# Edge units of 3, 3 and 11 in the three passes of the mixer, in place of 3, 5 and 9

## The chip, the cores and the metric

The kernel runs on one core of a Trainium2 chip. The metric is the device time of one execution in microseconds (us); lower is better. Before the change the median of three runs is 14417.6 us (14405.98 to 14417.92).

The core's engines run side by side, each through its own queue in order, and meet at semaphores: TensorE (PE in the rows, PEld its weight loads), VectorE (DVE), ScalarE (ACT), GpSimd (POOL) and SyncE (SP), which issues transfers.

## The reference, cut to what matters

6250 nodes of 256 features go through a graph layer, a mixer and a recurrent layer. The 206250 edges (each node with itself among them) are sorted by target node.

```python
xn = layernorm(x)
# graph layer
scores = h_src @ a_s + h_tgt @ a_t
ex = exp(scores - segment_max(scores, tgt)[tgt])
agg = segment_sum(h_src * (ex / segment_sum(ex, tgt)[tgt]), tgt)
gnn = project(h + agg)
# mixer: 4 layers of linear attention and a feed-forward block
for i in range(4):
    y = y + linear_attention(layernorm(y))
    y = y + gelu(layernorm(y) @ W1 + b1) @ W2 + b2
x = x + gnn + y
x = x + lstm_with_prefix_and_suffix_sums(layernorm(x))
```

Graph layer and mixer both start from `xn` and do not depend on each other.

## The kernel before

The nodes lie as 50 tiles of 125 rows; the mixer takes two tiles (250 rows) in a step, so 25 steps make a pass over the nodes. Each of the four mixer layers makes three passes. Pass 1 (`pass_a`) forms keys, values and the context; pass 2 (`pass_b`) forms queries and the attention product; pass 3 (`pass_c`) is the feed-forward block. Between passes PE, ACT, DVE and SP meet at a barrier; POOL doesn't take part in it.

The graph layer's edge sums ride along in these passes. Each of 125 partitions has 1650 edges in sorted order, and goes through them one after the other with a running maximum, a running denominator (`eden`) and a running weighted row (`ecar`). The edges are cut into units. Two units of 9 edges (`U0`) come ahead of the first layer; after that each step of a pass, the last one excepted, takes up one unit, with `UNITS[which]` edges in pass `which`. That is 24 units a pass and 17 edges over the three passes of a layer's step. `UC`, the largest unit, sizes the tiles, `UL` is the sum.

A unit goes through the engines like this:

- POOL (`edge_gather`, L420 to L428) waits until the unit's slot is free (there are four slots, `NSLOT`), and issues one indirect gather for each edge (L426): 125 rows of `node_tab`, one a partition. After the first gather it copies the next unit's indices (`edge_index`, L416, `UC` columns). POOL runs through all units in order and is held only by the slots.
- DVE (`max_found`, `max_parted`, `max_ready`, L430 to L457) takes up the landed unit: L437 waits for its gathers, L438 scans the maxima.
- ACT (`edge_weigh`, L460 to L474) takes exponents and scales the unit's rows, one instruction an edge (L473).
- DVE (`edge_sum`, L476 to L508) one step later scans the denominators (L484), then adds up the rows with two multiply-adds an edge (L495, one for each half of 128 features), each from the one before, and copies the last row to `ecar` (L508). The three parts of the next unit's maximum are laid between the edges: behind the edges 0, 1 and 2 where a unit has 3, behind the edges 1, 2 and 3 where it has more.
- SP (`edge_store`, L513 to L516) stores the unit to `edge_tab`; the landing of that store frees the slot.

The order on DVE in a step: the step's norm (and in pass 2 the query's softmax parts), then the edges (`edges(which, s, unit)`, the sum of unit s-1 and the maximum of unit s), then the residual of step s-1 (`resid_dve`, L623 on), which waits for PE's product of that step. In pass 3 the residual lets PE write the next product (`m_res`).

```python
def unit_place(layer, which, unit):
    slot, rnd, nth = unit
    n, ahead = UNITS[which], sum(UNITS[:which])
...
for j in range(n):                    # edge_gather, POOL
    pool.indirect_dma_start(eb[s][:, j, 0:HW], None, node_tab, ...).then_inc(e_got[s], 16)
    if j == 0:
        edge_index(pool, (u + 1) % (2 * NSLOT), c0 + n)
...
at = 1 if n > 3 else 0                # edge_sum, DVE
```

Of the kernel before, what the change touches and what calls it, by code (L numbers as in the profile page):

```python
# [42 lines left out]
EC = E // R  # L43
NSLOT = 4
NSTEP = NS - 1
UNITS = (3, 5, 9)
UC, UL = max(UNITS), sum(UNITS)
HW = D + 2
EW = D + 3
# [29 lines left out]
# [4 lines that stand above are left out]
    first = layer * (NSTEP * UL) + nth * n + (2 * U0 + NSTEP * ahead)  # L83
# [5 lines left out]
def gps_kernel(nc, x, src, dst, gnn_w, gnn_b, mag_b, attn_w, wq, wk, wv, wo, bo, g1, b1n, w1, b1, w2, b2,  # L89
# [17 lines left out]
    with top:  # L107
# [59 lines left out]
        with ExitStack() as mid:  # L167
# [229 lines left out]
            with ExitStack() as ctx:  # L397
# [306 lines left out]
                def _(pool):  # L704
# [11 lines left out]
                    def pair_units(layer, which):  # L716
                        with pool.Fori(0, NSTEP // (2 * NSLOT)) as i:
                            for u in range(2 * NSLOT):
                                edge_gather(pool, u, unit_place(layer, which, (u % NSLOT, i * 2 + u // NSLOT, i * (2 * NSLOT) + u)))

                    with pool.Fori(0, DEPTH) as layer:
                        for which in range(len(UNITS)):
                            pair_units(layer, which)
# [1071 lines left out]
```

## Time and profile before

| what | value |
|---|---|
| median of the runs | 14417.6 us |
| the profiled execution, its span | 14425.7 us |
| mixer, read off the forty slices | about 300 to 3490 us |
| PE busy over the span | 12650.9 us (88%) |
| DVE busy over the span | 6842.5 us (47%) |
| ACT busy over the span | 6802.9 us (47%) |
| POOL busy over the span | 2877.4 us (20%) |

The page gives no time for the profiled execution but its span from the first to the last instruction. The shares are of the whole span, three quarters of which is the recurrence at the end; what concerns the mixer is read in windows of it. "Idle before" in a row is the time in which the engine stood still ahead of the instruction, and behind the arrow what ended it: `issue` is time in which nothing shown was waited for, `POOLq` and `DVEq` are the engine's own sequencer at a semaphore.

### The profile page before, as it was taken

How to read it: one execution, taken by the hardware profiler on the slowest of the kernel's cores; microseconds unless marked ns; L12 is line 12 of the kernel's file. 1: busy time of each engine (PE TensorE's matmuls, PEld its weight loads, DVE VectorE, ACT ScalarE, POOL GpSimd, SP SyncE). 2: the span in 40 equal slices, each digit the busy share in tenths (PEclk: the TensorE clock that was granted, in tenths of full speed). 3: DMA queues.
4: the chain of work that ended last, by engine and by line, in shares of the span. 5: the costliest groups of instructions: out<-in, count | busy, mean ns of one | idle time of the engine just before them, and what ended most of it. 6: DMA issues, size and time to landing. Idle time of an engine off the chain costs nothing. (4 is left out here: it accounts for less than half of the span.)

```text
span 14425.7 us, 1970254 instructions
## 1 busy us (share of the span) xinstructions
PE 12650.9 (88%) x904808; PEld 11223.3 (78%) x904808; DVE 6842.5 (47%) x48363; ACT 6802.9 (47%) x42405; POOL 2877.4 (20%) x4598
## 2 busy tenths in 40 slices
PE   3697878878699999999999999999999999999998
PEld 2585766756588888888888888888888888888886
DVE  5868677775533333333333333333333333333335
ACT  2474655655144444444444444444444444444443
POOL 5675757667000000000000000000000000000000
PEclk7898998988899999999999999999999999999998
DMA  4454545545200000000000000000000000000000
GB/s 91 128 152 120 148 128 143 136 129 145 94 3 3 2 2 2 3 2 2 2 3 2 2 3 2 2 3 3 2 2 2 3 2 2 3 2 2 3 2 20
DMA packets 692140, 542.16 MB, mean 38 GB/s; under 512 B 545207, under 2 KB 595929, under 8 KB 679740
## 3 DMA queue, kind: packets, MB, share of 16 engines
q1 hardware_dynamic: 469456, 315.98, 8.8%
q0 software_dynamic: 221600, 223.50, 6.6%
q10 hardware_dynamic: 934, 0.99, 0.0%
q8 instruction: 57, 0.93, 0.0%
q14 instruction: 93, 0.76, 0.0%
HBM read 286.02 MB, written 252.14 MB: 37 GB/s over the span
## 5 line engine op out<-in xcount | busy, mean ns | idle before, releaser
L1510 PE MATMUL p_g<-ring,wh 128*32 128x16 f32 x800000 | 8099.8, 185 | 663.2 <-DVE ring L1613 401.0
L1510 PEld LDWEIGHTS p_g<-ring,wh 128*32 128x32 f32 x800000 | 7487.6, 109 | 1438.2 <-DVE ring L1613 1134.2
L1551 ACT ACTIVATE cell<-p_g 128x3 f32<-128x3 f32 x12500 | 2180.9, 174 | 5594.6 <-PE p_g L1510 5594.6
L1606 DVE CUSTOM_DVE_ANT_1 cj<-cell 128x4 f32<-128x4 f32 x12500 | 2038.6, 163 | 5732.3 <-ACT cell L1551 5732.3
L1648 POOL COPY hist<-ring 128x6 f32 x2501 | 475.3, 190 | 10239.6 <-POOLq L1647 10239.6
L426 POOL DMA_INDIRECT eb<-node_tab,eidx x1650 | 2128.2, 1290 | 1013.6 <-POOLq L424 587.6
L1484 PE MATMUL p_g<-xq,idn 128*32 128x24 f32 (+3 forms) x80032 | 1614.8, 189 | 61.6 <-PEq L1497 15.3
L1484 PEld LDWEIGHTS p_g<-xq,idn 128*32 128x32 f32 x80032 | 1254.7, 110 | 231.6 <-issue 15.5
L1613 DVE SCALAR_TENSOR_TENSOR ring<-og,p_g 128x1 f32<-128x1 f32 x6250 | 969.1, 155 | 631.9 <-ACT p_g L1555 1.8
L1555 ACT ACTIVATE tc<-cell 128x1 f32<-128x1 f32 x6250 | 1219.9, 195 | 0.0
L1555 ACT ACTIVATE p_g<-cell 128x1 f32<-128x1 f32 x6250 | 1089.4, 174 | 0.0
L1559 ACT ACTIVATE og<-p_g 128x1 f32<-128x1 f32 x6250 | 1071.9, 171 | 2.1 <-PE p_g L1510 1.8
L1606 DVE DVE_READ_ACCUMULATOR2_ANT cell<- 128x1 f32 x12500 | 1030.2, 82 | 0.0
L1559 ACT ACTIVATE p_g<-p_g 128x1 f32<-128x1 f32 x6250 | 1020.8, 163 | 0.0
L1613 DVE SCALAR_TENSOR_TENSOR ring<-p_g,tc 128x1 f32<-128x1 f32 x6250 | 992.0, 159 | 0.1
L495 DVE SCALAR_TENSOR_TENSOR eb<-eb,exb 125x128 f32<-125x128 f32 x2720 | 788.8, 344 | 0.0
L823 PE MATMUL p_o<-x 128*125 128x256 f32 x3200 | 707.5, 379 | 7.2 <-PEq L820 7.2
L836 PE MATMUL p<-x 128*128 128x250 f32 x3200 | 701.0, 377 | 12.6 <-PEq L829 11.0
L473 ACT ACTIVATE eb<-eb,exb 125x256 f32<-125x256 f32 x1650 | 690.3, 497 | 35.8
L836 PEld LDWEIGHTS p<-x 128*128 128x128 f32 x3200 | 612.2, 192 | 86.8 <-issue 14.8
L823 PEld LDWEIGHTS p_o<-x 128*125 128x125 f32 x3200 | 592.8, 188 | 93.5 <-issue 8.7
L1491 PE MATMUL p_g<-wh 128*32 128x96 f32 x10000 | 501.2, 257 | 0.0
(224 smaller groups left out, 7731.8 us busy)
## 6 DMA issues: line engine op xcount, KB each, us to landing
edge_tab<-eb SPq DMA_DIRECT2D x98, 1019.8 KB
edge_tab<-eb SPq DMA_DIRECT2D x96, 566.6 KB
edge_tab<-eb SPq DMA_DIRECT2D x96, 339.9 KB
eb<-node_tab,eidx POOLq DMA_INDIRECT x1650
xp_tab<-xo SPq DMA_DIRECT2D x50, 500.0 KB, 2.6
xq<-xp_tab SPq DMA_DIRECT2D x1251, 8.0 KB, 1.7
xq<-xp_tab SPq DMA_DIRECT2D x1250, 12.0 KB, 1.7
edge_tab<-eb SPq DMA_DIRECT2D x98, 118.4 KB
```

Of the source, the lines that this page charges most:

```text
L426: pool.indirect_dma_start(eb[s][:, j, 0:HW], None, node_tab, bass.IndirectOffsetOnAxis(ap=eidx[u][:, j:j + 1], axis=0)).then_inc(e_got[s], 16)
L473: a = act.activation(eb[s][:, j, 0:D], eb[s][:, j, 0:D], ACT.Copy, scale=exb[:, s, n + j:n + j + 1])
L495: dve.scalar_tensor_tensor(eb[s][:, j, half[h]], before, exb[:, s, j:j + 1], eb[s][:, j, half[h]], ALU.mult, ALU.add).then_inc(s_dve, 1)
L823: m = pe.matmul(p_o[0:R, j * D:(j + 1) * D], gt[:, gb_, m_, j * R:(j + 1) * R], w2s[:, m_, :], start=(m_ == 0), stop=(m_ == FC - 1))
L836: m = pe.matmul(p6[r][:, h * SR:(h + 1) * SR], w1s[:, k, m_ * 128:(m_ + 1) * 128], ht[:, b, k, :], start=(k == 0), stop=(k == KC - 1))
L1484: m = pe.matmul(to[32 * q:32 * q + 32, :, :, 0:W // 4], idn[:, 32 * q:32 * q + 32], xq[h][:, :, c0:c1].unsqueeze(3).broadcast_to([128, HB[ ...
L1510: m = pe.matmul(to[32 * q:32 * q + 32], wh[:, k, D * q + 32 * c:D * q + 32 * c + 32], ring[:, (s - 1) % TS, k:k + 1].broadcast_to([128, w] ...
L1551: act.activation(cell[:, s, k, 0:6:2], gate_at(h, u, k)[:, :, 0], ACT.Tanh).then_inc(l_s[k], 1)
L1555: return act.activation(to, cell[:, (s + 1) % TS, k, 5:6], ACT.Tanh)
L1559: return act.activation(to, gate_at(h, u, 2 + k)[:, :, 0], ACT.Tanh)
L1606: dve.tensor_tensor_reduce(cj[:, k, :].rearrange("p (a b) -> p a b", a=2), cell[:, s, k, 0:4].rearrange("p (a b) -> p a b", a=2), cell[:, ...
L1613: dve.scalar_tensor_tensor(ring[:, s, k:k + 1], gate, 1.0, th, ALU.add, ALU.mult).then_inc(l_h[turn((s + 1) % TS)[0]][k], 1)
```

## The change

One constant differs. Pass 2 takes units of 3 edges and pass 3 units of 11; pass 1 keeps 3. `UL` stays 17, so `U0` stays 9 and the number of units stays; `UC` becomes 11, and the tiles sized by it grow (`eb`, `eidx`, `emax`, `eden`, `eab`, `exb`), as does the copy of indices. By `at`, pass 2's units take the order of a unit of 3.

```diff
-UNITS = (3, 5, 9)
+UNITS = (3, 3, 11)
 UC, UL = max(UNITS), sum(UNITS)
```

## Rows read from the trace of the kernel before

**Rows 1.** Busy by stretch, second layer, passes 1 to 3: length, engines, PEclk, DMA, GB/s
```profile
1127.60:1263.50 135.90, 118.63 (x707) 103.05 (x706) 126.26 (x595) 88.14 (x264) 86.17 (x89) 1.00 0.49 125
1300.10:1515.60 215.50, 138.37 (x524) 105.12 (x523) 201.64 (x748) 97.22 (x220) 144.95 (x134) 0.84 0.50 133
1566.80:1878.00 311.20, 311.20 (x1502) 274.95 (x1501) 200.92 (x836) 230.20 (x482) 256.37 (x208) 1.00 0.59 157
```

**Rows 2.** Groups by line, POOL, 1497.1 to 1868.0 us (pass 3, second layer)
```profile
L426 POOL DMA_INDIRECT eb<-node_tab,eidx x216 | 286.9, 1328 | 77.7 <-issue 59.7 <-POOLq L424 17.3 <-POOLq L422 0.3
L416 POOL COPY eidx<-srci 125x9 int32 x24 | 8.0, 332 | 0.2
```

**Rows 3.** Groups by line, POOL, 3101.1 to 3470.0 us (pass 3, last layer)
```profile
L426 POOL DMA_INDIRECT eb<-node_tab,eidx x216 | 285.3, 1321 | 79.5 <-issue 60.3 <-POOLq L424 18.7 <-POOLq L422 0.3
```

**Rows 4.** Timeline, POOL, one unit late in pass 3: start, length, [idle before]
```profile
1853.56 1.22 POOL L426 DMA_INDIRECT eb<-node_tab,eidx  x1 [0.31 <-issue]
...
1858.32 1.25 POOL L426 DMA_INDIRECT eb<-node_tab,eidx  x1 [0.30 <-issue]
1859.87 1.80 POOL L426 DMA_INDIRECT eb<-node_tab,eidx  x1 [0.30 <-issue]
...
1863.49 1.21 POOL L426 DMA_INDIRECT eb<-node_tab,eidx  x1 [0.30 <-issue]
...
1868.05 1.21 POOL L426 DMA_INDIRECT eb<-node_tab,eidx  x1 [0.30 <-issue]
```

**Rows 5.** Timeline, DVE, the sum beside that unit
```profile
1856.32 0.15 DVE L437 COPY emax<-emax 125x1 f32<-125x1 f32 x1 [5.08 <-DMA eb<-node_tab,eidx]
...
1857.87 2.71 DVE L495 SCALAR_TENSOR_TENSOR eb<-eb,exb 125x128 f32<-125x128 f32 x10
1860.61 0.29 DVE L508 COPY ecar<-eb 125x256 f32<-125x256 f32 x1
```

**Rows 6.** Timeline, POOL, a gather in pass 3 of the third layer
```profile
2601.45 3.33 POOL L426 DMA_INDIRECT eb<-node_tab,eidx  x1 [0.30 <-issue]
```

**Rows 7.** Timeline, DVE, beside that gather
```profile
2600.99 2.71 DVE L495 SCALAR_TENSOR_TENSOR eb<-eb,exb 125x128 f32<-125x128 f32 x10
```

**Rows 8.** Waits, DVE, 1708 to 1874 us: total, times, longest
```profile
DVE emax L437 <- DMA eb<-node_tab,eidx: 33.4, 10, 5.1
```

**Rows 9.** Timeline, POOL, the first unit of pass 3, second layer
```profile
1497.12 1.23 POOL L426 DMA_INDIRECT eb<-node_tab,eidx  x1 [2.13 <-POOLq L424]
...
1509.66 1.24 POOL L426 DMA_INDIRECT eb<-node_tab,eidx  x1 [0.30 <-issue]
```

**Rows 10.** Timeline, DVE, late in pass 2 and first take-up in pass 3
```profile
1490.57 0.29 DVE L508 COPY ecar<-eb 125x256 f32<-125x256 f32 x1
...
1537.53 0.15 DVE L437 COPY emax<-emax 125x1 f32<-125x1 f32 x1
```

**Rows 11.** Timeline, DVE, a unit's sum in pass 2 and the residual behind it
```profile
1398.89 0.22 DVE L484 TENSOR_TENSOR_SCAN eden<-exb,eden 125x5 f32<-125x5 f32 x1
...
1402.46 0.29 DVE L508 COPY ecar<-eb 125x256 f32<-125x256 f32 x1
1402.67 0.74 DVE L628 TENSOR_TENSOR y<-y,p_o 125x256 f32 x2
```

**Rows 12.** Timeline, DVE, a unit's sum in pass 1
```profile
1201.98 0.22 DVE L484 TENSOR_TENSOR_SCAN eden<-exb,eden 125x3 f32<-125x3 f32 x1
...
1204.35 0.29 DVE L508 COPY ecar<-eb 125x256 f32<-125x256 f32 x1
```

**Rows 13.** Timeline, PE, the attention product of that step of pass 2
```profile
1398.63 3.40 PE L792 MATMUL p_o<-x 128*125 128x256 f32 x8
```

**Rows 14.** Busy by half microsecond in pass 2, columns as in rows 1
```profile
1342.50:1343.00 0.50, 0.47 (x3) 0.07 (x1) 0.50 (x3) 0.24 (x2) 0.20 (x2) 1.00 0.29 118
...
1347.00:1347.50 0.50, 0.00 (x0) 0.00 (x0) 0.50 (x2) 0.00 (x0) 0.15 (x1) 0.50 0.87 162
...
1353.50:1354.00 0.50, 0.50 (x3) 0.38 (x3) 0.47 (x2) 0.50 (x2) 0.50 (x1) 0.75 0.82 125
```

## The prediction

> **What bounds the kernel now.** I read the page's forty slices first: the mixer, the part that the change touches, lies between 300 and 3490 us of the 14425.7 us span; behind it comes the recurrence, which no edge unit reaches. Then the busy time by stretch for the three passes of one layer [rows 1], each stretch 22 steps long (from one unit's weighted sum to that of the 22nd after it). Pass 1 takes 135.9 / 22 = 6.18 us a step and pass 2 215.5 / 22 = 9.80; in both the reader sees VectorE (DVE) busy for 93 to 94% of the stretch and TensorE (PE) with gaps. Pass 3 takes 311.2 / 22 = 14.15 us a step, and there PE is busy for all 311.2 of 311.2 us. So passes 1 and 2 go by DVE, pass 3 by PE; that alone says that edges cost time in pass 2 and nothing in pass 3.
>
> The second look is at GpSimd (POOL), which issues one gather for each edge of a unit, in order, through all passes, up to four units ahead (four slots). In pass 3 of the second layer its 216 gathers are busy 286.9 us and idle 77.7 us, of which only 17.3 us is waiting for a semaphore (one wait for a slot at the start); the rest is 0.30 us of issue behind each [rows 2]. The last layer's pass reads the same [rows 3]. The timeline shows the pace: gathers of 1.21 us start 1.52 us apart (1863.49 to 1868.05 is three of them), and the unit that starts at 1853.56 is followed by the next at 1868.05, 14.49 us later [rows 4]. POOL is thus working without a break on units that take it as long as PE's step. It lives on a lead: the first unit of the pass has its last gather issued by 1509.66 + 1.24 = 1510.90 and DVE takes it up at 1537.53, 26.6 us later [rows 9, 10]; near the end DVE waits for it (a unit's last gather ends 0.31 us before 1853.56 [rows 4], DVE takes it up 3.1 us later, at 1856.32, after 5.08 us of waiting [rows 5]), and 10 of the waits in the pass's second half are for a gather, 33.4 us in all [rows 8]. Pass 3 already ends on POOL's pace.
>
> One more thing sets that pace. In each unit one gather is long: 1859.87 takes 1.80 us in place of 1.21 [rows 4]. It begins inside the run of ten multiply-adds that end DVE's sum (2.71 us from 1857.87, copy of the carry to 1860.90 [rows 5]) and ends 0.77 us after that copy. The gather at 1858.32, 0.45 us into the run, is not held (1.25 us). Another, 0.46 us into such a run, is held for 3.33 us [rows 6, 7].
>
> **The change, part by part.** The total of 17 edges a step stays; two leave pass 2 and two join pass 3. Pass 1, the two units ahead of the first layer (9 edges each) and everything outside the mixer stay.
>
> Pass 2, DVE. From the eden scan to the end of the carry copy a unit of 5 takes 1398.89 to 1402.75 = 3.86 us [rows 11], one of 3 takes 1201.98 to 1204.64 = 2.66 us [rows 12]: 1.20 us a step to gain, the ceiling. Next late is PE's attention product, which the residual behind the sum waits for: in this step it ends at 1398.63 + 3.40 = 1402.03 [rows 13], 0.64 us before the residual's start at 1402.67 [rows 11], so this step gains 0.64. That is a half-clock step. The clock's mean of 0.84 over the pass [rows 1] is 32% at 0.5 and 68% at 1.0; I take 0.68 x 1.20 + 0.32 x 0.64 = 1.02 us a step (ends 0.64 and 1.20). ScalarE and POOL get less to do there and are hidden.
>
> Pass 2 counts only up to where POOL's work for pass 3 starts, since pass 3 ends by POOL. The first gather of pass 3 starts at 1497.12 after a wait [rows 9]; its slot is that of the unit whose carry copy ends at 1490.86 [rows 10], the 21st of the pass's 24, plus 6.26 us until its store has landed. So the start moves forward by 21 x 1.02 = 21.4 us a layer. A smaller store may land sooner, by at most these 6.26; I count none.
>
> Pass 3, POOL: two more gathers, 2 x 1.52 = 3.04 us a unit. Next, DVE's closing run gets four more multiply-adds: from the start of ten to the copy behind them it is 1860.61 - 1857.87 = 2.74 us [rows 5], 0.27 each and 1.1 for four. The gather that is held is held to the run's end, and once POOL sets the pace its place in the run is fixed, for DVE's sum starts on the landing of POOL's own last gather. So the hold grows by 1.1 too. From the unit above: 14.49 + 3.04 + 1.1 = 18.6; from the pass's mean with its copies of the indices, (286.9 + 77.7 - 17.3 + 8.0) / 24 = 14.80 [rows 2], 18.9. I take 18.7. Bounds: no growth of the hold, 17.7; another gather caught (below), 20.2.
>
> PE's 14.15 a step is then 4.5 us short of POOL's unit. The lead, 26.6 less the 3.1 us that a landing takes, is 23.5 us and is used up after some six units, in place of about 14 (24 less the 10 that wait). DVE in pass 3 is busy 200.9 / 22 = 9.1 us a step and 1.1 more, ScalarE 230.2 / 22 = 10.5 us, and not over 11/9 of it, 12.8, after [rows 1]: both below 18.7. Slots: a unit's slot is free some 12 us after DVE takes up the next (1860.90 - 1856.32, 1.1 more, and 6.26 for a store), and POOL wants it two units (37 us) on. So none of these comes up; the cover that goes is the lead.
>
> The first two units of a pass are gathered while DVE is still in pass 2 or between passes: before 1510.90 + 0.30 - 1497.12 = 14.08, after 17.1 each [rows 9]. Sum of POOL's stretch, first gather to the first of the next layer: before 1868.05 - 1497.12 = 370.9; after 2 x 17.1 + 22 x 18.7 = 445.6; +74.7 us a layer. Behind the last gather two sums of DVE are 1.1 longer, but PE, no longer late, starts its last products sooner; between 0 and +2.2 a layer, I take 0.
>
> A layer: +74.7 - 21.4 = +53.3; four layers +213 us. The profiled span of 14425.7 is 8 us above the median of the runs, 0.06%; I add the difference to the median: 14417.6 + 213 = 14631 us, 1.5% slower.
>
> **A rule to weigh.** The Trainium skill, "SBUF — State Buffer", section "Who interferes with whom", says that VectorE operations with two SBUF inputs and GpSimd operations that read SBUF exclude each other, the lock being kept for one whole instruction. The trace agrees that a gather waits on VectorE, but not on the length: the holds of 1.80 and 3.33 us [rows 4, 6] outlast a multiply-add (0.27 us apart) several times and end with the run. By the page's length a hold would be short and would not grow, which is the first rival; by the trace's it grows, which is the forecast.
>
> **Rivals.** *Hold does not grow (0.12).* If a gather were let in between two multiply-adds, at a distance from its start and not at the run's end, the unit would be 14.5 to 14.8 and 3.04, about 17.7: 22 x 4 x 1.0 = 88 us less, 14543. For it: the gather 0.45 us into a run passed. Against: every long gather read here ends with a run.
>
> *The earlier gather is caught (0.10).* The gathers at 0.45 us (passed) and 0.46 us (held) lie on the two sides of an edge. If the earlier one is held in each unit, the hold is 3.33 + 1.1 - 1.21 = 3.22 in place of 1.80 + 1.1 - 1.21 = 1.69: unit 20.2, 22 x 4 x 1.5 = 132 us more, 14763. Against it: in the waiting half of pass 3 the 1.80 kind is the rule.
>
> *The lead lasts, faster (0.05).* If POOL's lead covers the longer units, pass 3 stays at PE's 14.15 us and only pass 2's gain of 24 x 1.02 is left: 4 x 24.5 = 98 us, 14320. It decides at 14.15 + 23.5 / 22 = 15.2 us a unit, 1.38 us a gather. For it: PE's full busy row. Against: 1.52 us a gather without any hold, and waits on gathers already at 9 edges.
>
> *PE falls to the half clock in pass 3 (0.02).* In pass 2 a PE idle from 1342.97 (0.47 us busy in the half microsecond from 1342.5) was at 0.50 by 1347.0 and back at 1.00 within 1353.5 to 1354.0 [rows 14]. Gaps of 4.5 us may do so in pass 3; 6.75 us at half clock lose 3.4 us, and 14.15 + 3.4 = 17.5 still fits under 18.7. Only a clock at half throughout would bind: 28.3 a step, 22 x 4 x 9.6 = 845 us more, 15476.
>
> **How the numbers follow.** The forecast has 0.68; its own range, unit 18.4 to 19.0 and pass 2 at 0.64 to 1.20, is 14590 to 14680. The remaining 0.03 is for gains and losses that cancel. For 8 in 10 the range reaches to the hold that does not grow, with pass 2's full ceiling (21 x 4 x 0.18 = 15 us), and to the caught gather for most units: 14520 to 14750. What a measurement can tell from no change is 0.2%, 29 us. Faster is the lead's 0.05; within 0.2% the 0.03; slower the other four cases, 0.92.
>
> **What would show it.** In pass 3 of the new profile: POOL's wait for a slot gone; units 18.6 to 18.9 us apart; one gather a unit of 2.8 to 3.1 us ending 0.77 us behind a carry copy; DVE waiting on gathers in some 18 of 24 units; PE no longer full. In pass 2: steps of 8.6 to 9.2 us and more waits ahead of the residual. Wrong would be pass 3 steps near 14, holds that stay at 1.8, or a pass 2 that keeps 9.8.

## The result, and the profile after

The kernel with units of 3, 3 and 11 edges takes 14644.4 us (median of 4 runs, 14640.5 to 14644.9); the kernel before takes 14415.6 us beside it (4 runs, 14406.0 to 14417.9). The ratio is 1.0159, 95% interval 1.0147 to 1.0172: slower by 229 us. The forecast was 14631 us, range 14520 to 14750.

The page of the profile after, its first lines:

```profile
span 14638.7 us, 1970258 instructions
PE 12719.0 (87%) x904808; PEld 11244.6 (77%) x904808; DVE 6832.8 (47%) x48363; ACT 6788.1 (46%) x42405; POOL 2935.1 (20%) x4598
```

They tell almost nothing: POOL is busy for a fifth of the span. The stage has to be read by itself. Busy time by stretch for the three passes of the second layer, columns as in [rows 1], whose lines these answer to, again 22 steps each:

```profile
1184.40:1320.90 136.50, 119.35 (x711) 103.77 (x712) 126.80 (x598) 88.16 (x264) 84.56 (x88) 1.00 0.48 125
1354.90:1550.40 195.50, 130.77 (x524) 99.06 (x523) 176.32 (x660) 79.34 (x176) 93.06 (x91) 0.87 0.35 91
1601.10:1991.80 390.70, 341.20 (x1513) 291.21 (x1513) 226.82 (x923) 245.85 (x529) 320.24 (x249) 0.94 0.58 155
```

The reader is to see three things. Pass 1 is as it was (6.20 us a step). Pass 2 went from 9.80 to 195.5 / 22 = 8.89 us a step. Pass 3 went from 14.15 to 390.7 / 22 = 17.76 us, and PE, which filled it to the last microsecond before, now stands idle for 49.5 us of it. POOL is busy for 320.2 us, and of the 70.5 us left nearly all is the 0.30 us of issue behind each gather: POOL is the row that is full, though its busy share reads 82% and PE's 87%.

POOL's groups by line in pass 3, first gather to the first of the next layer, as [rows 2] (columns: instructions | busy, mean ns | idle before, and what ended it):

```profile
L426 POOL DMA_INDIRECT eb<-node_tab,eidx x265 | 364.0, 1374 | 84.0 <-issue 67.5 <-POOLq L424 11.0 <-POOLq L422 5.5
L416 POOL COPY eidx<-srci 125x11 int32 x24 | 5.1, 214 | 0.2
```

The 264 gathers of the pass (the window's last one is the next layer's) came to be 48 more and each 46 ns longer in the mean. What the mean hides is in the timeline. POOL, one unit late in pass 3, beside [rows 4], and then DVE's sum beside it, as [rows 5]:

```profile
1943.85 1.21 POOL L426 DMA_INDIRECT eb<-node_tab,eidx  x1 [0.30 <-POOLq L422]
...
1948.49 1.21 POOL L426 DMA_INDIRECT eb<-node_tab,eidx  x1 [0.30 <-issue]
1950.01 3.09 POOL L426 DMA_INDIRECT eb<-node_tab,eidx  x1 [0.30 <-issue]
1953.40 1.21 POOL L426 DMA_INDIRECT eb<-node_tab,eidx  x1 [0.30 <-issue]
...
1962.49 1.21 POOL L426 DMA_INDIRECT eb<-node_tab,eidx  x1 [0.30 <-issue]
...
1968.66 2.82 POOL L426 DMA_INDIRECT eb<-node_tab,eidx  x1 [0.30 <-issue]
```

```profile
1946.63 0.15 DVE L437 COPY emax<-emax 125x1 f32<-125x1 f32 x1 [7.64 <-DMA eb<-node_tab,eidx]
...
1948.25 3.75 DVE L495 SCALAR_TENSOR_TENSOR eb<-eb,exb 125x128 f32<-125x128 f32 x14
1952.04 0.29 DVE L508 COPY ecar<-eb 125x256 f32<-125x256 f32 x1
```

One unit takes POOL 1962.49 - 1943.85 = 18.64 us, eleven gathers of which one is held. The held one starts 1.76 us into a run of fourteen multiply-adds and ends at 1953.10, 0.77 us behind the end of the copy at 1952.33, the same distance as before. DVE waits 7.64 us for the unit whose last gather POOL has just issued. All such waits of the pass (total, times, longest), against 33.4 us in 10 in the second half before [rows 8]:

```profile
DVE emax L437 <- DMA eb<-node_tab,eidx: 140.1, 20, 8.0
```

So the sum in the trace is this. POOL's stretch of pass 3 was 372.5, 370.9 and 372.8 us in the first three layers, and is 450.0, 448.0 and 451.9: +77.9 in the mean. Pass 2, from POOL's first gather of it to the first of pass 3, was 241.5, 243.6, 241.9 and 242.6 us in the four layers and is 223.6, 221.6, 221.6 and 221.4: -20.3. Four times 57.6 is 230 us, of the 229 measured.

### The profile page after: what moved, and what is told of

The parts are those of the page before. It is cut to its first block and busy times, and to the rows that moved or that the text cites. A ratio compares the mean times of both kernels' runs of the same rounds, so it can differ in the third digit from the quotient of the medians.

```text
span 14638.7 us, 1970258 instructions
## 1 busy us (share of the span) xinstructions
PE 12719.0 (87%) x904808; PEld 11244.6 (77%) x904808; DVE 6832.8 (47%) x48363; ACT 6788.1 (46%) x42405; POOL 2935.1 (20%) x4598
## 5 line engine op out<-in xcount | busy, mean ns | idle before, releaser
L426 POOL DMA_INDIRECT eb<-node_tab,eidx x1650 | 2200.2, 1333 | 1182.1 <-POOLq L424 703.3
L1484 PE MATMUL p_g<-xq,idn 128*32 128x24 f32 (+3 forms) x80032 | 1614.8, 189 | 62.5 <-PEq L1497 15.5
L823 PE MATMUL p_o<-x 128*125 128x256 f32 x3200 | 782.5, 407 | 17.8 <-PEq L820 12.2
L823 PEld LDWEIGHTS p_o<-x 128*125 128x125 f32 x3200 | 642.5, 204 | 138.4 <-issue 31.5
L610 PE MATMUL p_t<-idn,z_m 125*128 125x125 f32 x1200 | 209.5, 303 | 477.0 <-PEq L607 474.5
```

The source lines that it names most:

```text
L426: pool.indirect_dma_start(eb[s][:, j, 0:HW], None, node_tab, bass.IndirectOffsetOnAxis(ap=eidx[u][:, j:j + 1], axis=0)).then_inc(e_got[s], 16)
L823: m = pe.matmul(p_o[0:R, j * D:(j + 1) * D], gt[:, gb_, m_, j * R:(j + 1) * R], w2s[:, m_, :], start=(m_ == 0), stop=(m_ == FC - 1))
L1484: m = pe.matmul(to[32 * q:32 * q + 32, :, :, 0:W // 4], idn[:, 32 * q:32 * q + 32], xq[h][:, :, c0:c1].unsqueeze(3).broadcast_to([128, HB[ ...
```

## The experiments

Two theories stood after this. **Hold:** a gather that is caught waits for the end of the whole run of multiply-adds, so eleven edges cost POOL twice a unit, 3 us of gathers and 1 us of hold. **Gathers only (rival):** the hold is a length of its own, or follows from POOL's rate, and the eleven gathers explain all. A second question was whether units of other sizes, without the hold, would be worth their shorter pass 2. Ratios are against the kernel before on the same chip (14407.3, 14407.8 and 14406.9 us in the three groups of runs).

**e1_gather: only the gathers.** The kernel before with two more gathers in each unit of pass 3, into a tile that nobody reads; DVE waits for eleven and sums nine.

```
+ EXTRA = 2
...                                       # not shown: the tile spare, the count that DVE waits for
+ for j in range(more):                    # more = EXTRA in pass 3
+     pool.indirect_dma_start(spare[s][:, j, :], None, node_tab, ...).then_inc(e_got[s], 16)
```

> The kernel before (3, 5, 9), with two more gathers behind the nine of each unit of pass 3; they fetch rows that the unit has already and land in a tile that nobody reads, and VectorE waits for all eleven. VectorE's sums, ScalarE and PE keep 9 edges. If POOL's gathers set pass 3 (theory): unit 14.5 to 14.8 + 3.04 = 17.6 us, hold unchanged at 1.8 to 2.1 us, stretch 2 x 17.1 + 22 x 17.6 = 421 us in place of 371, +50 a layer, 14618 us (14590 to 14640). If it is the edges' work on VectorE, ScalarE or PE's clock that made the changed kernel slow (rival): no change, 14416 us within 0.2%.

Measured: 14617.0 us, ratio 1.0148 (1.0131 to 1.0165). POOL's groups by line, pass 3 of the second layer:

```profile
L429 POOL DMA_INDIRECT eb<-node_tab,eidx x217 | 282.1, 1300 | 65.9 <-issue 54.9 <-POOLq L427 6.3 <-POOLq L425 4.8
L434 POOL DMA_INDIRECT spare<-node_tab,eidx x48 | 60.7, 1264 | 14.6 <-issue 14.6
```

An extra gather costs (60.7 + 14.6) / 48 = 1.57 us of POOL. The unit is 17.6 us in the mean, the stretch 424 us, 52 more than before; four times 52 is 208 of the 210 us measured. With the sum left at nine edges the held gather stays at 1.8 to 2.1 us in most units. The gathers alone are thus worth 210 us; what is left of the 450 us stretch, 26 us a layer or 1.07 a unit, goes with the sum's two edges.

**e2_long: only the longer run.** The kernel before with four more multiply-adds, into a tile that nobody reads, at the end of each sum of nine edges.

```
+ if n > 5:
+     for q in range(4):
+         dve.scalar_tensor_tensor(idle[:, half[q % 2]], eb[s][:, n - 1, half[q % 2]], ..., ALU.mult, ALU.add)
```

> The kernel before (3, 5, 9), with four more multiply-adds at the end of VectorE's sum in units of 9 edges, into a tile that nobody reads: the closing run has fourteen in place of ten, the gathers stay nine. If the held gather is held to the run's end (theory): the long gather of a unit grows by 1.1 us, to 2.8 to 3.1 late in pass 3, the unit from 14.6 to 15.7 us, past PE's 14.15, and the stretch from 371 to about 385 us: +14 a layer, 14470 us (14440 to 14500). If the hold has another cause (rival): long gathers stay at 1.8 to 2.1 us and the time within 0.2% of 14416 us, since VectorE has room in pass 3 and only two sums a layer lie behind the last gather (+9 us in all).

Measured: 14476.7 us, ratio 1.005 (1.0034 to 1.0067): 69 us lost with not one gather more. The timeline of POOL late in pass 3, and DVE's beside it:

```profile
1863.89 1.21 POOL L427 DMA_INDIRECT eb<-node_tab,eidx  x1 [0.30 <-issue]
1865.40 3.11 POOL L427 DMA_INDIRECT eb<-node_tab,eidx  x1 [0.30 <-issue]
1868.82 1.21 POOL L427 DMA_INDIRECT eb<-node_tab,eidx  x1 [0.30 <-issue]
```

```profile
1863.67 2.71 DVE L496 SCALAR_TENSOR_TENSOR eb<-eb,exb 125x128 f32<-125x128 f32 x10
1866.30 1.13 DVE L512 SCALAR_TENSOR_TENSOR idle<-eb,exb 125x128 f32<-125x128 f32 x4
1867.46 0.29 DVE L516 COPY ecar<-eb 125x256 f32<-125x256 f32 x1
```

The gather that took 1.80 us before takes 3.11, ending 0.76 us behind the copy. The copy starts 3.79 us after the run's start, where it was 2.74 [rows 5], 1.05 later; the other 0.26 us of the hold come from the gather's start, 1.73 us into the run and not 2.00. POOL's stretch of pass 3 is 388.3 us in the mean (389.2, 389.8, 386.0), 16.3 more than before; four times that is 65 of the 69 us. Against the rival this is the decisive row, since POOL has the same nine gathers as before.

**e3_break: the run broken up.** The changed kernel with a copy of one element behind each edge in the long run.

```
+ if n > 5 and 4 <= j < n - 1:
+     dve.tensor_copy(brk[:, UC + j:UC + j + 1], brk[:, j:j + 1])
...                                       # not shown: the tile brk and its first values
```

> The changed kernel (3, 3, 11), with a copy of one element a partition laid on VectorE behind each edge from the fifth to the last but one in units of more than 5 edges. If an instruction of another kind ends a run for POOL (theory): the hold of 2.8 to 3.1 us goes to 1.2 to 1.4, the unit to 16.8 + 0.2 = 17.0 us, the stretch to 2 x 17.1 + 22 x 17.0 = 408 us from 450, -40 a layer, 14484 us (14460 to 14530). If the gather is held until the sum as a whole ends, whatever stands in it (rival): holds and units grow by the copies' 0.5 us, 14644 + 44 = 14690 us.

Measured: 14508.4 us, ratio 1.0072 (1.0055 to 1.0088); 101 us above the kernel before on its chip, where the changed kernel was 229 above it on another: 128 us less, by adding work to DVE. POOL's groups by line in pass 3, and its timeline late in it:

```profile
L427 POOL DMA_INDIRECT eb<-node_tab,eidx x264 | 327.6, 1241 | 87.0 <-issue 70.8 <-POOLq L425 13.8 <-POOLq L423 2.4
```

```profile
1860.56 1.22 POOL L427 DMA_INDIRECT eb<-node_tab,eidx  x1 [0.31 <-issue]
1862.08 1.21 POOL L427 DMA_INDIRECT eb<-node_tab,eidx  x1 [0.30 <-issue]
1863.60 1.36 POOL L427 DMA_INDIRECT eb<-node_tab,eidx  x1 [0.30 <-issue]
```

DVE beside it, a part of the run:

```profile
1861.45 0.14 DVE L500 COPY brk<-brk 125x1 f32<-125x1 f32 x1
1861.52 0.60 DVE L496 SCALAR_TENSOR_TENSOR eb<-eb,exb 125x128 f32<-125x128 f32 x2
1862.04 0.14 DVE L500 COPY brk<-brk 125x1 f32<-125x1 f32 x1
...
1863.28 0.60 DVE L496 SCALAR_TENSOR_TENSOR eb<-eb,exb 125x128 f32<-125x128 f32 x2
1863.91 0.29 DVE L511 COPY ecar<-eb 125x256 f32<-125x256 f32 x1
```

The gather of 1862.08 begins within the broken run and takes 1.21 us. In this unit only the one that meets the last pair is held, to 1864.96, again 0.76 us behind the carry's copy, and that costs 0.15. The mean falls from 1374 to 1241 ns, the unit to 17.1 us, the stretch to 415.6 in the mean (413.5, 414.7, 418.5). That is 34.4 us less than the changed kernel's 450.0, four times which is 138, against some 128 measured. It missed its expected 14484 by 24 us: the stretch was put at 408, without the wait for a slot at the pass's start, which is in POOLq L425's 13.8 us.

**e4_spread: the run broken up without new work.** The changed kernel, with the three groups of small operations on the coming unit's maximum put behind edges 1, 4 and 7 of a long unit, not 1, 2 and 3.

```
- if coming and j == at + 1:
+ if coming and j == at + (3 if n > 5 else 1):
- if coming and j == at + 2:
+ if coming and j == at + (6 if n > 5 else 2):
```

> The changed kernel (3, 3, 11), with the three parts of the next unit's maximum behind edges 1, 4 and 7 of a long unit in place of 1, 2 and 3: same instructions, no run of multiply-adds longer than six. Theory: a gather held in a run of six is let in at its end, which costs 0 to 0.8 us a unit in place of 1.7: unit 17.0 to 17.6 us, 14644 - 100 = 14540 us (14500 to 14590). If small operations with two inputs from SBUF are no break (rival), the hold lasts to the end of the sum as before and the time stays at 14644 within 0.2%.

Measured: 14539.0 us, ratio 1.0092 (1.0075 to 1.0109). POOL's groups by line in pass 3:

```profile
L426 POOL DMA_INDIRECT eb<-node_tab,eidx x264 | 333.7, 1264 | 86.7 <-issue 70.8 <-POOLq L424 13.8 <-POOLq L422 2.1
```

Runs of six multiply-adds in place of one of fourteen: units of 17.3 to 17.4 us. The time is 132 us above the kernel before on its chip, so moving two groups of operations that were there anyway gives 97 of e3's 128 us back. The trace also says what the hold ends with. A held gather late in pass 3, and DVE beside it:

```profile
1865.92 1.68 POOL L426 DMA_INDIRECT eb<-node_tab,eidx  x1 [0.30 <-issue]
```

```profile
1864.85 1.66 DVE L495 SCALAR_TENSOR_TENSOR eb<-eb,exb 125x128 f32<-125x128 f32 x6
1866.42 0.17 DVE L457 TENSOR_TENSOR eab<-eab,emax 125x11 f32<-125x11 f32 x1
1866.51 1.66 DVE L495 SCALAR_TENSOR_TENSOR eb<-eb,exb 125x128 f32<-125x128 f32 x6
```

The gather ends at 1867.60, 1.09 us behind the end of the second run of six (1866.51), while the third is under way; 34 held gathers of this trace end behind such an operation. In the changed kernel it was 1953.10 - 1952.00 = 1.10, and in e2 1.08, there with the carry's copy behind the run. So the hold goes with the run and not with that copy, and one small operation of 0.17 us with two inputs is enough to end it.

**e5_3_4_10 and e6_3_4_10_break: one edge moved in place of two**, without and with the copies of e3.

```
- UNITS = (3, 5, 9)
+ UNITS = (3, 4, 10)
```

> Units of 3, 4 and 10. Theory: pass 3's unit is 14.6 + 1.52 + 0.55 = 16.7 us, still past PE's 14.15; stretch 2 x 15.6 + 22 x 16.7 = 399 us from 371; pass 2 gains half of what it did with 3 edges, about 10 us a layer: +18 a layer, 14407 + 70 = 14477 us (14450 to 14500). If the cost of the changed kernel set in only at 11 edges (rival, a limit that 10 does not reach), the gain of pass 2 alone is left: 14367 us.

> Units of 3, 4 and 10 with the one-element copies between the edges of long units. Theory: without the hold the unit is 15.3 + 0.25 = 15.5 us; stretch 2 x 15.6 + 22 x 15.5 = 372 us as before the change, and POOL's start into pass 3 is 10 us earlier: -9 a layer, 14407 - 38 = 14369 us (14350 to 14395), faster than both. If the copies do no more than to take part of the hold away where it is longest (rival), the unit stays at 16 us or more and the time at or above 14407 us.

Measured: 14497.3 us, ratio 1.0062 (1.0048 to 1.0075), and 14403.6 us, ratio 0.9996 (0.9987 to 1.0005). POOL's groups by line in pass 3 of e5, then of e6, then DVE's waits for gathers in e6:

```profile
L426 POOL DMA_INDIRECT eb<-node_tab,eidx x240 | 325.3, 1355 | 78.3 <-issue 64.8 <-POOLq L424 12.3 <-POOLq L422 1.2
```

```profile
L427 POOL DMA_INDIRECT eb<-node_tab,eidx x240 | 298.5, 1244 | 81.4 <-issue 67.0 <-POOLq L425 13.9 <-POOLq L423 0.5
```

```profile
DVE emax L438 <- DMA eb<-node_tab,eidx: 59.3, 16, 6.0
```

The mechanism holds at the third size (median units of 16.6 us with the hold, 15.6 without), but both came out later than expected, e5 by 20 us and within its range, e6 by 35, and e6 is not told apart from the kernel before. In e6 the stretch was put at 372 and is 383: POOL stands some 9 us for a slot at the pass's start (in POOLq L425's 13.9), which I had left out, and the unit is 0.1 longer; four times 11 is more than the whole miss. DVE still waits for 16 gathers: the lead of four slots doesn't cover 15.6 us a unit.

**e7_3_5_9_break: the copies in the kernel before**, units of 3, 5 and 9; edit as in e3.

> The kernel before (3, 5, 9) with the same copies. Theory: the unit is 13.8 + 0.25 = 14.1 us, PE's pace, the waits of VectorE on gathers late in pass 3 go, and PE, full in this pass already, gains next to nothing: 14407 us, -20 to 0. If the hold costs time by itself and not through POOL's pace (rival), 22 x 4 x 0.8 = 70 us come free: 14337 us.

Measured: 14408.2 us, ratio 1.0001 (0.9992 to 1.001). POOL's groups by line in pass 3, and DVE's longest two waits there:

```profile
L427 POOL DMA_INDIRECT eb<-node_tab,eidx x216 | 266.7, 1235 | 80.5 <-issue 62.7 <-POOLq L425 17.8
```

```profile
DVE y L631 <- DVEq L626: 86.6, 23, 5.7
DVE z_m L604 <- DVEq L602: 24.4, 24, 9.0
```

The holds are nearly gone (1235 ns in the mean against 1328 [rows 2], the longest of this pass 1.60 us), POOL's unit is 14.1 us, and no wait for a gather is left; but DVE now waits for PE's product, at PE's own step of 14.0 us, and the time doesn't move: from DVE's first take-up of a pass 3 to that of the next layer it is 377.3 us in the mean and was 377.2. The hold thus costs nothing by itself: only what it adds to a POOL that sets the pace.

**e8_pass2: what pass 2 is worth alone.** The kernel before, with the last two edges of each pass-2 unit left out of DVE's sum and ScalarE's weighing, though gathered.

```
- for j in range(n):                      # in the weighing and in the sum
+ for j in range(3 if n == 5 else n):
- at = 1 if n > 3 else 0
+ at = 1 if n > 5 else 0
```

> The kernel before (3, 5, 9), but VectorE and ScalarE leave the last two edges of each unit of pass 2 out of the scaling and the sum; all gathers and stores stay, pass 3 stays at 9. It shows what pass 2's part of the change is worth alone. Theory: a step of pass 2 gets 0.9 to 1.0 us shorter, as in the changed kernel (8.9 from 9.8), 24 steps, four layers: -88 us, 14320 us (14305 to 14340). If pass 2's gain is lost at the next barrier (rival), 14407 us within 0.2%.

Measured: 14341.7 us, ratio 0.9955 (0.994 to 0.997): 66 us gained, 43 to 86 by the interval, a little less than the 88 that I expected. In the trace pass 2 is 20 us shorter a layer, with steps of 8.96 to 9.02 us; four times 20 lies within the interval, and passes 1 and 3 are as before to within 1.1 us. So the gain of pass 2 isn't lost at the next barrier. DVE's waits for the attention product in pass 2, first in this kernel and then in the changed one:

```profile
DVE y L628 <- DVEq L623: 9.0, 13, 1.8
```

```profile
DVE y L628 <- DVEq L623: 7.3, 14, 0.9
```

Before it was 1.3 us in 4:

```profile
DVE y L628 <- DVEq L623: 1.3, 4, 0.4
```

With units of 4 the step is 9.1 to 9.2 us, with 3 it is 8.9: the first edge taken out of pass 2 gives some 0.65 us a step, the second 0.25, and with 3 DVE waits for PE's product, which is late next.

**e9_six_break and e10_six: a longer lead**, units of 3, 4 and 10 with six slots, with and without the copies.

```
- NSLOT = 4
+ NSLOT = 6
- UNITS = (3, 5, 9)
+ UNITS = (3, 4, 10)
...                                       # not shown: what follows from six slots; e9 has e3's copies too
```

> Units of 3, 4 and 10 with the one-element copies, and six slots in place of four, so that POOL may run six units ahead (seven semaphores of the last stage are those of the mixer's barrier, which is over by then). Theory: POOL enters pass 3 two steps of pass 2 (18 us) earlier and its 9 us of waiting for a slot at the start go; 27 us a layer of lead against the 15 us by which pass 3 of the kernel with four slots was longer than PE's (392 from 377): pass 3 goes by PE again and pass 2's gain of 15 us a layer is left, 14408 - 60 = 14348 us (14335 to 14375), faster than both. If POOL's pace in pass 3 decides and no lead helps (rival), 14404 us as with four slots.

> The same with six slots and without the copies, so with the hold: unit 16.7 us. Theory: the 27 us a layer of lead come off the 14497 us of units of 3, 4 and 10 with four slots: 14390 us (14365 to 14420). If no lead helps (rival), 14497 us.

Measured: e9 14352.8 us, ratio 0.9962 (0.9948 to 0.9975), 54 us faster than the kernel before; e10 14401.8 us, ratio 0.9997 (0.9988 to 1.0006). POOL's groups by line in pass 3 of e9, then of e10, then e9's busy time within pass 3 (columns as in [rows 1]) and DVE's longest wait there:

```profile
L427 POOL DMA_INDIRECT eb<-node_tab,eidx x240 | 296.6, 1236 | 72.8 <-issue 62.0 <-POOLq L425 6.6 <-POOLq L423 4.1
```

```profile
L426 POOL DMA_INDIRECT eb<-node_tab,eidx x240 | 320.2, 1334 | 72.8 <-issue 61.3 <-POOLq L424 6.6 <-POOLq L422 4.9
```

```profile
1500.00:1800.00 300.00, 295.13 (x1420) 259.81 (x1420) 205.20 (x920) 233.82 (x490) 243.72 (x213) 1.00 0.64 171
```

```profile
DVE y L631 <- DVEq L626: 76.6, 23, 6.0
```

In e9 pass 3 is back at PE's step of 14.2 to 14.3 us, PE is busy for 98% of the stretch, and no wait of DVE's is for a gather: the lead is long enough for a POOL unit of 15.6 us. In e10 the held gather keeps the unit above what the lead covers, and pass 3 has 15.1 us a step. Neither the copies (e6) nor the slots (e10) alone are told apart from before; both together are 54 us better; with neither, e5 loses 89. By DVE's first take-ups pass 2 of e9 is 18.3 us shorter a layer than before (234.4 from 252.7) and pass 3 4.9 longer (382.1 from 377.2); four times the 13.4 that is left is 54. Six slots with the units of before were not run.

## Why the prediction was right, point by point

- **What bounds.** Right: pass 3 went over to POOL's pace, pass 2 followed DVE. PE's full row before was no proof of slack elsewhere; e1, which leaves PE's work alone, loses 210 us. But "Pass 3 already ends on POOL's pace" does not hold for the kernel before: e7 takes POOL's unit to 14.1 us, and the pass stays at 377 us. POOL was level with PE, and PE set the pass. The sum is not touched by it, since it goes by POOL's stretch.
- **Gathers.** 3.04 us a unit were predicted; e1's mean unit is 2.8 longer than the 14.8 before.
- **The hold grows by the longer run.** Predicted 2.8 to 3.1 us, ending 0.77 behind the carry's copy; measured 3.09 and 2.82 in the two units shown; from the sixth unit of the second layer's pass on there is one hold a unit, 19 in all, of 2.82 to 3.12 us. e2, e3 and e4 show that the unbroken run's length is the cause. One reading was off: in the second half of the old pass 3, where DVE waits, holds of about 2.06 us are commoner than the 1.80 that was called the rule. Both kinds grew by 1.05, to 3.11 and 2.85. The rival "hold does not grow" falls with e2.
- **The page's rule.** The Trainium skill, "SBUF — State Buffer", section "Who interferes with whom", keeps the lock for one whole instruction. The runs agree that DVE's operations keep a gather out; e2's gather was held across ten and four multiply-adds to the end of both. The prediction took from the page that a hold would be short. That does not follow: a multiply-add is 0.344 us long in the mean (the row below, from the page of the changed kernel's profile) and the next starts 0.26 us behind it (e2's four move the copy by 1.05), so that in the records one is always under way within a run. No run here tells a lock kept for the run from one kept for each of its instructions in turn.

```profile
L495 DVE SCALAR_TENSOR_TENSOR eb<-eb,exb 125x128 f32<-125x128 f32 x2720 | 775.2, 344 | 0.0
```

- **Unit and stretch.** Predicted 18.7 us; the median units of the four layers are 18.66, 18.57, 18.70 and 18.60. The stretch came to 450 us and not 445.6, because some units near the pass's start are longer: from the third unit on the mean is 18.90, 18.82 and 18.99 us in the first three layers. In the second layer the fifth unit took 22.4 us, and in front of it POOL waited 2.62 us for a slot, a wait which I had said would go:

```profile
1601.35 1.21 POOL L426 DMA_INDIRECT eb<-node_tab,eidx  x1 [0.30 <-issue]
1605.18 3.62 POOL L426 DMA_INDIRECT eb<-node_tab,eidx  x1 [2.62 <-POOLq L424]
```

- **Pass 2.** Predicted 1.02 us a step (0.64 to 1.20); measured 0.91. POOL's start was put 21.4 us earlier and is 20.3. The freed slot's store landed sooner, 5.4 us behind the carry's copy against 6.26 before; I had counted that as none.
- **Lead.** DVE waits for 20 of the pass's 24 units, where I had some 18: the lead is used up after four units and not six. The sum goes by POOL's stretch, so nothing in it moves.
- **The clock.** PE's mean granted clock in pass 3 is 0.94 and was 1.00: the spells at 0.50 of the last rival came. PE is busy for 341.2 / 22 = 15.5 us a step with them, still below POOL's 17.8, so they were hidden under POOL, as that rival's numbers had it (17.5 below 18.7).
- **The size.** The forecast of +213 us is 16 short. Pass 3 is mis-sized by 3.2 us a layer (77.9 for 74.7) and pass 2 by 1.1: 17 us over four layers. A slip in the ranges: a unit of 18.4 to 19.0 us and pass 2 at 0.64 to 1.20 give 14590 to 14689, not 14680.

Not shown: why some gathers that begin within a run pass. The prediction saw an edge between 0.45 and 0.46 us, but the start alone does not decide. In the traces of the kernel before, the changed one, e1, e2, e5, e8 and e10, whose long runs have ten multiply-adds or more, none of 292 gathers that begin in a run's first 0.3 us is held (longer than 1.45 us), 19 of 196 that begin 0.3 to 0.6 us in are, and 541 of 588 that begin later, up to 0.3 us before the last multiply-add. One of those that pass, in the changed kernel's first layer, begins 1.52 us into a run of fourteen, and the next is held:

```profile
776.00 1.22 POOL L426 DMA_INDIRECT eb<-node_tab,eidx  x1 [0.30 <-issue]
777.52 1.80 POOL L426 DMA_INDIRECT eb<-node_tab,eidx  x1 [0.30 <-issue]
```

Not tested: whether operations of DVE other than the one-element copy and the small ones of e4 break a run.

## What to carry to other kernels

A pass in which one engine is busy for 100% can have a second one close behind it that the busy rows don't show: take the distance between its units in the timeline, not its busy share, and ask how long its lead lasts, before work is moved there. Where a gather on POOL runs beside long chains on DVE, look for the one long gather in each unit and what ends with it; a small operation within the chain let it in here and gave some 128 us back. A remedy that moves nothing alone (e6, e7, e10) may be half of one: remove the pace and lengthen the lead together.

## What the runs showed of the hardware

A gather caught by an unbroken run of multiply-adds on DVE is held to the run's end. With runs of six (e4), ten, fourteen, and ten and four, the held gathers shown end 1.08 to 1.10 us behind the end of the run; where the carry's copy follows, that is 0.76 to 0.77 us behind the copy's end. The gather takes 1.80 us with ten, starting 2.00 us into the run [rows 4, 5], 3.09 with fourteen, starting 1.76 in, and 3.11 with ten and four, starting 1.73 in. A copy of one element between pairs, 0.14 us long, was enough to let a gather through at its plain 1.21 us (e3), and a small operation of 0.17 us was enough to end a hold (e4). A gather costs POOL 1.52 us, 1.21 busy and 0.30 of issue, and DVE, where it waits for one, goes on some 3.1 us after the gather's end.
